# Transposing quantised and normalised rows by DMA instead of on TensorE, in a kernel of fp8-like attention product and vector lookup

## What was changed

Quantised rows of tiles 3 and on, and normalised rows of tiles 2 and on, are transposed by DMAs that the sync engine issues (SBUF to SBUF). Tiles before these are transposed on TensorE as before. For the normalised rows, ScalarE now writes the high f16 part row by row, VectorE the low one, both into the space of the loaded gate matrix, and one DMA transposes the two together (128 x 1024 f16, 256 KB) two steps ahead of its use; the quantised rows are 128 x 512 bf16, 128 KB. The transposed quantised rows have four buffers instead of two, the normalised rows and fetched rows five instead of four. The sync engine's queue issues, in step n, the transpose of tile n+2's normalised rows, that of tile n+5's quantised rows, and the store of tile n-1, in this order, each with the waits for what it needs. On ScalarE the normalisation of tile n+2 stands ahead of the scaling for the quantisation, and on VectorE the low part stands right behind the row number.

```diff
--- before.py
+++ after.py
@@ -50,6 +50,7 @@
     KT = D // P
     NT = B * S // P
     TB = S // P
+    ZR = 5
     NCH = 4
     TC = NT // NCH
     GF = G // P
@@ -81,15 +82,16 @@
         ctx_sb = sb("ctx_sb", [P, NT, D], F32)
         qw = sb("qw", [P, NT, D], BF16)
         qx = sb("qx", [P, 4, D], BF16)
-        qxT = sb("qxT", [P, 2, KT, P], BF16)
+        qxT = sb("qxT", [P, 4, KT, P], BF16)
         val = sb("val", [P, 2, 2, D], F32)
         magic = sb("magic", [P, 2, 2, D], BF16)
-        z2 = sb("z2", [P, 4, D], F32)
-        z2hi = sb("z2hi", [P, 2, KT, P], F16)
-        z2lo = sb("z2lo", [P, 2, KT, P], F16)
+        z2 = sb("z2", [P, ZR, D], F32)
+        z2T = sb("z2T", [P, 2, 2 * KT, P], F16)
+        z2hi, z2lo = z2T[:, :, 0:KT, :], z2T[:, :, KT:2 * KT, :]
         gate_sb = sb("gate_sb", [P, GF + 1, D], F32)
         whi = sb("whi", [P, KT, G], F16)
         wlo = sb("wlo", [P, KT, G], F16)
+        z2_split = gate_sb[:, 0:2, :].bitcast(F16).rearrange("p s (h d) -> p s h d", h=2)
         ident = sb("ident", [P, P], F32)
         ident_bf = sb("ident_bf", [P, P], BF16)
         spread = sb("spread", [P, 3, P], F32)
@@ -199,11 +201,13 @@
         z2_T = sem("z2_T")
         hi_done = sem("hi_done")
         lo_done = sem("lo_done")
+        qx_landed = [sem(f"qx_landed{i}") for i in range(TB)]
+        z2_landed = [sem(f"z2_landed{i}") for i in range(2)]
         scores_done = sem("scores_done")
         top_done = sem("top_done")
         idx_done = sem("idx_done")
         row_done = sem("row_done")
-        gathered = [sem(f"gathered{j}") for j in range(TB)]
+        gathered = [sem(f"gathered{j}") for j in range(ZR)]
         sum_done = sem("sum_done")
         last_sum_done = sem("last_sum_done")
         stored = sem("stored")
@@ -250,6 +254,13 @@
 
         def last_tile(n):
             return n == NT - 1
+
+        PE_QX = 3
+        PE_Z2 = 2
+
+        def qx_landings(t):
+
+            return 16 * sum(u % TB == t % TB for u in range(PE_QX, t + 1))
 
         def ahead(n, k):
 
@@ -287,9 +298,35 @@
             load_gate(1)
             sp.dma_start(gate_sb[0:GR, GF, :], gate_w[GF * P:G, :]).then_inc(gate_loaded[2], 16)
             sp.dma_start(gb[:, :], gate_b.rearrange("(o g) -> o g", o=1).to_broadcast([P, G])).then_inc(gb_loaded, 16)
-            with sp.Fori(0, NT - 1) as n:
+
+            def transpose_qx(t):
+                sp.wait_ge(quant_done, x_quantised(t))
+                if t >= TB:
+                    sp.wait_ge(prod_done, t - TB + 1)
+                sp.dma_start_transpose(qxT[:, t % TB, :, :], qx[:, t % TB, :]).then_inc(qx_landed[t % TB], 16)
+
+            def transpose_z2(n):
+                sp.wait_ge(lo_done, n + 1)
+                sp.wait_ge(scores_done, n - 1)
+                sp.dma_start_transpose(z2T[:, n % 2, :, :],
+                                       z2_split[:, n % 2, :, :].rearrange("p h d -> p (h d)")).then_inc(z2_landed[n % 2], 16)
+
+            def store(n):
                 sp.wait_ge(sum_done, n + 1)
                 sp.dma_start(out_rows[n], x_sb[:, n, :]).then_inc(stored, 16)
+
+            transpose_qx(3)
+            transpose_qx(4)
+
+            def step(n, b, j):
+                if ahead(n, 2):
+                    transpose_z2(n + 2)
+                if ahead(n, 5):
+                    transpose_qx(n + 5)
+                if n:
+                    store(n - 1)
+
+            steps(step)
             for i, (lo, hi) in enumerate(LAST_PIECES):
                 sp.wait_ge(last_sum_done, i + 1)
                 sp.dma_start(out_rows[NT - 1, :, lo:hi], x_sb[:, NT - 1, lo:hi]).then_inc(stored, 16)
@@ -406,13 +443,13 @@
             def gather(n, b, j):
                 pool.wait_ge(row_done, n + 1)
                 pool.indirect_dma_start(
-                    out=z2[:, j, :], out_offset=None, in_=pool_rows,
+                    out=z2[:, n % ZR, :], out_offset=None, in_=pool_rows,
                     in_offset=bass.IndirectOffsetOnAxis(ap=pool_row[:, j:j + 1], axis=0),
-                    bounds_check=(V - 1) * L + LAYER, oob_is_err=False).then_inc(gathered[j], 16)
+                    bounds_check=(V - 1) * L + LAYER, oob_is_err=False).then_inc(gathered[n % ZR], 16)
 
             def add_gathered(n, b, j):
-                pool.wait_ge(gathered[j], 16 * (b + 1))
-                pool.tensor_tensor(x_sb[:, n, :], x_sb[:, n, :], z2[:, j, :], ALU.add).then_inc(sum_done, 1)
+                pool.wait_ge(gathered[n % ZR], 16 * (n // ZR + 1))
+                pool.tensor_tensor(x_sb[:, n, :], x_sb[:, n, :], z2[:, n % ZR, :], ALU.add).then_inc(sum_done, 1)
 
             def step(n, b, j):
                 if last_tile(n):
@@ -428,7 +465,12 @@
                 if ahead(n, 3):
                     coefficients2(n + 3, (j + 3) % 2)
                 if unit:
-                    pool.wait_ge(qx_T, n + 2 + (n >= LAST_STEP - 1))
+                    last_x = max(t for kind, t in unit if kind == "x")
+                    if last_x - TB < PE_QX:
+                        pool.wait_ge(qx_T, last_x - TB + 1)
+                    for kind, t in unit:
+                        if kind == "x" and t - TB >= PE_QX:
+                            pool.wait_ge(qx_landed[t % TB], qx_landings(t - TB))
                     quantise(unit, n + NFIRST, (j + NFIRST) % 2, (j + 5 + (n == LAST_STEP)) % 4,
                              step=n if len(unit) == 2 else None)
                 if 1 <= n < NT - 1:
@@ -471,6 +513,13 @@
                 act.wait_ge(z2_T, n + 1)
                 act.activation(z2hi[:, par, :, :], trans[:, :].rearrange("p (k r) -> p k r", k=KT), ACT.Copy,
                                scale=Z_SCALE).then_inc(hi_done, 1)
+
+            def leading_rows(n, par):
+
+                if n - 2 >= PE_Z2:
+                    act.wait_ge(z2_landed[par], 16 * (n // 2 - 1))
+                act.wait_ge(z2_done, n + 1)
+                act.activation(z2_split[:, par, 0, :], z2[:, n % ZR, :], ACT.Copy, scale=Z_SCALE).then_inc(hi_done, 1)
 
             def gate_leading(k):
                 act.wait_ge(gate_T, k + 1)
@@ -523,32 +572,27 @@
             gate_leading(3)
             first_values(4)
             copy_qxT(1, 1)
-            copy_qxT(2, 0)
+            copy_qxT(2, 2)
             layernorm2(0, 0, 0)
             leading(0, 0)
             first_values(5)
             act.wait_ge(gb_loaded, 16)
             act.wait_ge(bias_scale_done, 1)
             act.activation(gb[:, :], gb[:, :], ACT.Copy, scale=gam[:, 4:5]).then_inc(bias_set, 1)
-            copy_qxT(3, 1)
             layernorm2(1, 1, 1)
             first_values(6)
             leading(1, 1)
 
             def step(n, b, j):
                 unit = unit_of(n)
+                if ahead(n, 2):
+                    if n + 2 >= ZR:
+                        act.wait_ge(sum_done, n + 3 - ZR)
+                    layernorm2(n + 2, (n + 2) % ZR, j % 2)
+                    leading_rows(n + 2, j % 2)
                 if unit:
                     act.wait_ge(quant_done, tiles_through(n + NFIRST - 2))
                     values(unit, (j + NFIRST) % 2)
-                if ahead(n, 4):
-                    copy_qxT(n + 4, j % 2)
-                if ahead(n, 2):
-
-                    if n >= 2:
-                        act.wait_ge(sum_done, n - 1)
-                    layernorm2(n + 2, (j + 2) % 4, j % 2)
-                if ahead(n, 2):
-                    leading(n + 2, j % 2)
 
             steps(step)
 
@@ -608,6 +652,12 @@
                                          z2hi[:, par, :, :], ALU.mult, ALU.subtract).then_inc(lo_done, 1)
 
 
+
+            def rest_rows(n, par):
+
+                dve.wait_ge(hi_done, n + 1)
+                dve.scalar_tensor_tensor(z2_split[:, par, 1, :], z2[:, n % ZR, :], Z_SCALE, z2_split[:, par, 0, :],
+                                         ALU.mult, ALU.subtract).then_inc(lo_done, 1)
 
             def z_max(i, tiles=None):
                 tiles = tiles or range(i * TC, (i + 1) * TC)
@@ -800,6 +850,8 @@
                 dve.tensor_scalar(pool_row[:, j:j + 1], idx8[:, par, 0:1], float(L), float(LAYER),
                                   ALU.mult, ALU.add).then_inc(row_done, 1)
 
+                if ahead(n, 2):
+                    rest_rows(n + 2, par)
                 wait_stats = lambda: dve.wait_ge(st2_done, n + 4)
                 if unit:
                     exponents(n + NFIRST, slot, len(unit))
@@ -811,12 +863,10 @@
                 if ahead(n, 3):
                     dve.wait_ge(coef2_done, n + 2)
                     variance2(n + 3, 1 - par)
-                if ahead(n, 2):
-                    rest(n + 2, par)
                 if last_tile(n):
-                    dve.wait_ge(gathered[j], 16 * (b + 1))
+                    dve.wait_ge(gathered[n % ZR], 16 * (n // ZR + 1))
                     for lo, hi in LAST_PIECES:
-                        dve.tensor_tensor(x_sb[:, n, lo:hi], x_sb[:, n, lo:hi], z2[:, j, lo:hi],
```

(23 more changed lines are left out.)

## The program it belongs to

```python
def _fp8_quant_dequant(x):
    amax = jnp.max(jnp.abs(x))
    scale = FP8_E4M3_MAX / jnp.maximum(amax, EPS)
    q = jnp.clip(x * scale, -FP8_E4M3_MAX, FP8_E4M3_MAX).astype(jnp.float8_e4m3fn)
    return q.astype(jnp.float32) / scale

def _L0_xattn_ref(input, weight, bias):
    return jnp.einsum('bmk,bkn->bmn', _fp8_quant_dequant(input), _fp8_quant_dequant(weight)) + bias

def _L0_ffn_ref(x, gate_w, gate_b, vector_pool):
    scores = jnp.einsum('bsh,vh->bsv', x, gate_w) + gate_b
    max_idx = jnp.argmax(scores, axis=-1)
    safe_idx = jnp.minimum(max_idx, num_vector - 1)
    replacement = vector_pool[safe_idx, LAYER_IDX]
    keep = (max_idx == num_vector)[..., None]
    return jnp.where(keep, x, replacement)

x = x + _L0_xattn_ref(_layernorm(x), ctx_2048, mask_Bx1xS2_ff0)
x = x + _L0_ffn_ref(_layernorm(x), L0_ffn_gate_w, L0_ffn_gate_b, L0_ffn_vector_pool)
```

## The kernel as it stood

| what | value |
|---|---|
| measured time, median of 3 | 202.97 us |
| profiled execution, its time / its span | 202.13 us / 200.3 us |
| PE busy | 143.9 us, 72% of the span |
| DVE busy | 157.8 us, 79% |
| POOL busy | 133.3 us, 67% |
| ACT busy | 69.8 us, 35% |
| share of PE in the chain that ended last | 60% |
| busy time in 120 to 135 us: PE / DVE / POOL / ACT | 15.00 / 13.05 / 13.17 / 6.23 us |
| low f16 part on DVE (L607) | 689 ns each, 16 times |
| high f16 part on ACT (L472) | 597 ns each, 16 times |
| PE idle just before the scores of tiles 14 and 15 | 0.23 and 0.24 us, waiting for the low part |
| gather (L408) from issue to landing | median 3.5 us |

### Its profile

How to read it: one execution, slowest core, us unless ns; L and a number is a source line. 1 busy time by engine, 2 the same in 40 slices (tenths; PEclk the granted TensorE clock), 3 DMA queues, 4 the chain that set the end, 5 groups by cost and what they waited for, 6 DMA issues and landing times.

```text
span 200.3 us, 2418 instructions
## 1 busy us (share of the span) xinstructions
PE 143.9 (72%) x811; PEld 83.8 (42%) x811; DVE 157.8 (79%) x264; ACT 69.8 (35%) x96; POOL 133.3 (67%) x165
## 2 busy tenths in 40 slices
PE   0000005354669689999999999999999999999900
PEld 0000005243233264664665656646646556455500
DVE  1699999899958859989989898898797594673551
ACT  2113308795636162353333423623421314021000
POOL 2416694987484959989888889889888426234440
PEclk9999999958556969999999999999999999999985
DMA  6999999997007600110320311311303222133033
GB/s 217 346 398 386 386 388 289 193 207 135 0 0 109 100 3 0 52 47 10 105 82 23 108 54 52 105 51 56 105 0 110 74 83 56 52 105 105 23 134 105
DMA packets 11529, 24.31 MB, mean 121 GB/s; under 512 B 795, under 2 KB 1051, under 8 KB 11518
## 3 DMA queue, kind: packets, MB, share of 16 engines
q1 hardware_dynamic: 8126, 15.79, 21.6%
q0 software_dynamic: 3392, 8.39, 19.6%
HBM read 19.98 MB, written 4.19 MB: 121 GB/s over the span
## 4 chain that ended last, share of the span: by engine, by line
PE 60%; DVE 21%; DMA 5%; POOL 5%; ACT 4%; issue 2%; SPq 0%; DVEq 0%; POOLq 0%
PE scores L849 16%; PE scores L850 16%; PE scores L851 16%; PE prod L836 7%; DVE cmax L702 4%; PE trans L842 4%; DMA ctx_sb<-in_ctx 4%; DVE stats L693 3%; DVE cmax L617 3%; DVE magic L570 2%; PE trans L830 2%; DMA z<-in_L_ffn_vector_pool,pool_row 2%; DVE magic L562 2%; POOL val L332 1%; DVE val L577 1%
## 5 line engine op out<-in xcount | busy, mean ns | idle before, releaser
L849 PE MATMUL scores<-whi,z2lo 128*128 128x512 f16 (+1 forms) x192 | 66.4, 346 | 0.5 <-DVE z2lo L607 0.5
L850 PE MATMUL scores<-wlo,z2hi 128*128 128x512 f16 (+1 forms) x192 | 66.3, 345 | 0.0
L851 PE MATMUL scores<-whi,z2hi 128*128 128x512 f16 (+1 forms) x192 | 66.1, 344 | 0.0
L408 POOL DMA_INDIRECT z<-in_L_ffn_vector_pool,pool_row x16 | 18.4, 1151 | 26.0 <-DVE pool_row L800 21.4
L607 DVE SCALAR_TENSOR_TENSOR z2lo<-trans,z2hi 128x512 f16<-128x512 f32 x16 | 11.0, 689 | 22.1 <-ACT z2hi L472 22.1
L463 ACT COPY qxT<-trans 128x512 bf16<-128x512 bf16 x16 | 9.4, 586 | 49.2 <-PE trans L830 49.2
L849 PEld LDWEIGHTS scores<-whi,z2lo 128*128 128x128 f16 x192 | 19.0, 99 | 15.8 <-DVE z2lo L607 1.4
L851 PEld LDWEIGHTS scores<-whi,z2hi 128*128 128x128 f16 x192 | 19.0, 99 | 15.8 <-issue 0.6
L864 PE MATMUL prod<-ident,spread 128*128 128x128 f32 x2 | 0.9, 462 | 33.7 <-DVE spread L629 33.7
L850 PEld LDWEIGHTS scores<-wlo,z2hi 128*128 128x128 f16 x192 | 19.1, 99 | 13.8 <-issue 0.3
L798 DVE FIND_INDEX8 idx<-top,sums 128x8 uint32<-128x1251 f32 x16 | 23.3, 1454 | 0.0
(11 more groups left out here) (80 smaller groups left out, 232.4 us busy)
## 6 DMA issues: line engine op xcount, KB each, us to landing
ctx_sb<-in_ctx SPq DMA_DIRECT2D x4, 1024.0 KB, 13.1
x_sb<-in_mask_Bx1xS_ff POOLq DMA_DIRECT2D x4, 1024.0 KB, 14.9
out<-x_sb SPq DMA_DIRECT2D x15, 256.0 KB, 2.0
x_sb<-in_x SPq DMA_DIRECT2D x3, 1024.0 KB, 13.8
gate_sb<-in_L_ffn_gate_w SPq DMA_DIRECT2D x1, 1280.0 KB, 15.1
x_sb<-in_x SPq DMA_DIRECT2D x2, 512.0 KB, 3.9
gate_sb<-in_L_ffn_gate_w SPq DMA_DIRECT2D x1, 1024.0 KB, 14.4
gb<-in_L_ffn_gate_b SPq DMA_DIRECT2D x1, 625.5 KB, 12.7
```

Of the source, the lines that this page charges most:

```text
L408: pool.indirect_dma_start(out=z2[:, j, :], out_offset=None, in_=pool_rows, in_offset=bass.IndirectOffsetOnAxis(ap=pool_row[:, j:j + 1], ax ...
L849: pe.matmul(dst, z2lo[:, par, k, :], whi[:, k, lo:hi], start=k == 0, stop=False)
L850: pe.matmul(dst, z2hi[:, par, k, :], wlo[:, k, lo:hi], start=False, stop=False)
L851: last = pe.matmul(dst, z2hi[:, par, k, :], whi[:, k, lo:hi], start=False, stop=k == KT - 1)
```

## Expected

TensorE was the limit, with GpSimd's loop and the DMA loops close behind. Gains of 0.25 us in ten steps and 0.4 in three gave 202.97 - 2.5 - 1.2 = 199.3 us, range 195.5 to 210.

## Timing with the edit

Slower: a run takes 4.0% more time than it did.

The changed kernel takes 211.37 us (median of 4 runs, 209.37 to 212.72); the kernel before takes 202.72 us. The ratio is 1.040, with a 95% interval of 1.029 to 1.051. Ratios leave out slow runs, here the one of 212.72 us, while the medians hold all runs. The forecast was 199.3 us. The profiled execution after took 209.37 us and has a span of 207.6 us, 7.3 us more than the 200.3 before.

What follows compares the result with a forecast made beforehand.

Steps and rivals of the forecast that it cites:

- TensorE is the limit before: From the first score tile to the last TensorE sets the time, one step lasting 7.90 us.
- the 7.24 us of the forecast: TensorE's own work in a step once both sets of transposes, 0.22 and 0.44 us, are off it.
- D: Time from issue to landing of a transposing DMA, put at 4 us, twice a plain 256 KB store.
- a loop of two steps: Row numbers, low part, transposing DMA, then scores of tile n+2: 7.5 us a step with a 4 us landing.
- a loop of three: Sync queue, transpose behind the store that awaits GpSimd's add, then scores: 7.65 us a step with a 4 us landing.
- the term in front, 12.0: Time in us from a step's product to the end of the add that its store waits for, from the old trace.
- The sum: 202.97 - 2.5 - 1.2 = 199.3 us, from 0.25 us gained in ten steps and 0.4 in the following three.
- GpSimd's own pace: GpSimd's loop from gather to add, with a 0.2 us gap: about 7.5 us in the ten steps that still quantise.
- The first and the last tiles: No term for the first; about nothing gained in the last step, low-part waits being exchanged for the DMA wait.
- The way to the other side: Transposes queue behind stores and gathers, landing in 6 us: three-step loop 8.3 us, kernel about 209; slower by over 1% 0.38.

## Looking back

### Why the prediction was wrong

The main cause of the measured slowdown is that the scores now wait for the landing of a 256 KB transposing DMA at the end of a chain through VectorE, GpSimd and the sync engine's queue. With each landing awaited one step later than in the change (the scores computed are those of the tile before) and all work and all DMAs kept, the kernel took 200.3 us instead of 211.4. The second cause is the low f16 part (the remainder of the normalised rows beside their high f16 part) on VectorE: cut to 8 columns it gave 204.6 us, and both edits together 195.75 us. Without both, the kernel is 7.0 us faster than the one before (202.7). What each cause costs depends on the other: the low part 200.3 - 195.75 = 4.5 us when TensorE doesn't wait for the DMA, and 211.4 - 204.6 = 6.8 when it does; the wait 204.6 - 195.75 = 8.9 us with the short low part, and 211.4 - 200.3 = 11.1 with the whole one. That -7.0 + 4.5 + 11.1 gives the measured 8.6 us is so by construction and no test of the split. The kernel before varied between 201.8 and 202.7 us from one set of runs to the next, and the changed one from 209.4 to 212.7 us within its own, so each term is good to 1 or 2 us.

The 11.1 us are not all in the steady steps. In the profiled executions the two kernels differ by 9.5 us: 3.1 us in the step with the first tile that comes by DMA, 3.1 in the eight steps after it, 0.7 in the next two, 3.5 between the last product and the end, less 0.8 before all of them. In the kernel that awaits each landing a step later the first of these tiles is needed a step later and the last one never, so a kernel with right scores would not get all of it.

Point by point, against the forecast of 199.3 us:

- *TensorE is the limit before, and the change takes 0.66 us of transposes off each step.* Right as to the work: its busy time fell by 7.8 us, a step in which it waited for nothing took the 7.24 us of the forecast (the products of tiles 5 and 6 start at 91.21 and 98.45), and the kernel with neither cause was 7.0 us faster.
- *The transposing DMA takes about 4 us to land, twice a plain store.* Close: the median was 4.3 us, from 3.9 to 5.6. The forecast did not fail on this term's typical size. Its highest values do cost: a transpose issued at 171.11 us took 5.63 us, and the scores behind it waited 1.51 us; for one issued at 154.81, which took 5.29, they waited 0.23.
- *With D for the DMA's time to land, a loop of two steps lasts 4.6 (to the issue of the transpose) + D + 6.35 (the scores), and a loop of three 12.0 (to the end of GpSimd's add) + 0.6 (the store's issue) + D + 6.35, so 7.5 and 7.65 us a step.* The form of the loops was right and the term in front, 12.0, was the step that failed. It took the place of the low part in time from the old trace (0.69 us right behind the row number) and left GpSimd's end at 12.0 us. In the trace after, the low part takes up to 1.67 us, and it now stands ahead of the quantisation's instructions on VectorE, for whose shifted values GpSimd waits (6.5 us in all, where it was 1.0). GpSimd's add ends 13.7 us after the score maximum starts, which it does within 0.2 us of the product (138.33 - 124.61), and the three-step loop measured 25.09 us, not 22.95: 1.7 us of it from this term, 0.3 from the DMA and 0.2 from the scores, which makes 8.36 us a step instead of 7.65. Over the eight steps from tile 5 to tile 13 that is 67.67 us against 61.2.
- *VectorE was not taken as a limit.* The sum named TensorE, GpSimd and the DMA loops only. VectorE had 0.4 to 0.9 us of idle time in a quantising step before, just ahead of the low part. With the wait for the DMA moved a step later its pace was 8.18 us, more than the 7.90 of the whole step before: the low part took 0.93 us there in place of 0.69, and the first instruction of the quantisation 1.56 in place of 0.84, which is the larger part. So with this order of VectorE's work a faster DMA alone would not have made most of the ten steps that quantise shorter than before.
- *GpSimd's own pace was put at 7.5 us.* A step took 7.73 us in the kernel with both causes removed, 0.32 of it GpSimd's wait for VectorE: the smaller error.
- *The first and the last tiles were given nothing.* Tile 2 is the first to come by DMA. Its low part stands behind the row number of tile 0 on VectorE, its transpose was issued at 80.8 us, and TensorE waited 3.5 us for it and lost 3.0 us to the old pace in that one step. At the end, where no product stands between the scores of two tiles, the kernel lost another 1.9 us.
- *The way to the other side, D of 6 us through queueing behind stores and gathers, and 209 us.* The direction and nearly the time were met by luck, by another way: D stayed at 4.3. By the forecast's own terms D of 6 us gives 8.5 us a step in the loop of two, the longer one, and some 210 us. With the store moved a step back in the queue, so that no transpose waited behind it, a step in the middle fell from 8.33 to 7.78 us, yet the kernel still took 211.3 us; in the profile two falls of TensorE's clock and a longer end stood against the gain.

Why the low part became slow is seen beside GpSimd's add (timelines of VectorE and GpSimd in the kernel after; start us, length us):

```profile
111.26 0.81 DVE L659 SCALAR_TENSOR_TENSOR gate_sb<-z,gate_sb 128x512 f16<-128x512 f32 x1
...
119.82 1.67 DVE L659 SCALAR_TENSOR_TENSOR gate_sb<-z,gate_sb 128x512 f16<-128x512 f32 x1
```

```profile
111.48 1.72 POOL L452 TENSOR_TENSOR x_sb<-x_sb,z 128x512 f32<-128x512 f32 x1
...
119.67 1.27 POOL L452 TENSOR_TENSOR x_sb<-x_sb,z 128x512 f32<-128x512 f32 x1
```

Where the add starts first (119.67), the low part takes 1.67 us; where the low part starts first (111.26), the add takes 1.72 us instead of 1.27. So it is in all eight steps in which the two overlap: four low parts of 1.40 to 1.67 us, and four adds of 1.71 or 1.72. In the last four steps, away from any add, the low part takes 0.68 us. One waits for the other, as far as these lengths show. Before, the low part read one operand from PSUM, took 657 to 692 ns each of its 16 times, and came after an idle gap:

```profile
128.99 0.69 DVE L607 SCALAR_TENSOR_TENSOR z2lo<-trans,z2hi 128x512 f16<-128x512 f32 x1 [0.81 <-ACT z2hi L472]
```

The Trainium skill, page "SBUF — State Buffer", section "SBUF: two separate sides", says that VectorE and GpSimd share one pair of SBUF ports as an exclusive lock, and that a VectorE instruction with two SBUF inputs takes part in it against a GpSimd instruction that reads SBUF. The two pairs of lengths above agree with it: one behind the other, at 0.68 and 1.27 us, they would end at 121.62 and 113.21 us, and they ended at 121.49 and 113.20. The change turned an instruction with one SBUF input into one with two and moved it from an idle gap to the time of the add.

What stays open: how much of the short low part's gain comes from the lock and how much from the instruction's own 0.69 us, as the run took both away at once (0.26 to 0.42 us of the instruction were left); and what the whole low part would cost at its old place at the end of VectorE's step, which no run tried.

### What to carry to other kernels

When work is moved off the busiest engine, walk round every closed chain that the new path makes, with each engine's new order in it, and give the next two busiest engines a sum of their own; a DMA's landing time is a term of such a chain unless the consumer has a whole tile more to wait. Here one more tile of distance was worth 11 us, of which the profiles put 3.1 in the eight steady steps and the most at the first tile and the end; halving the DMA's size was worth only 4. The Trainium skill, page "DMA: Bandwidth & Descriptors", section "Rules for kernel authors", advises to issue a DMA early and wait on it late; the runs agree, with 211.4 us against 200.3 where each landing is awaited a step later. Before an operand moves from PSUM to SBUF, look what GpSimd does at that time. And split such a change: the quantised rows alone by DMA gave 200.2 us, 1.2% faster than before, while the whole was 4% slower.

### What the runs showed that had not been expected

- Size matters little for a transposing DMA here: the 256 KB one of the normalised rows landed in 4.3 us (median), the same one at 128 KB in 3.5, and the 128 KB one of the quantised rows in 2.4. Each held the sync engine for 1.19 to 1.3 us at its issue, where a plain store holds it for 0.34.
- The transposes raised the number of DMA packets from 11,529 to 33,385, of which 22,651 are under 512 bytes, and the mean DMA share in the middle of the kernel (90 to 150 us) from 0.20 to 0.47. The gather's median time to landing between 100 and 140 us rose from 3.7 to 4.7 us.
- Waits of TensorE can cost a second time through its clock. In the kernel with the short low part, after waits of 3.55 and 2.36 us, the granted clock fell to 0.5 of full speed, the lower of the two levels (1.2 GHz), in the scores that followed, which then took 8.06 instead of 6.38 us: 1.7 us more, each time. In the profiled execution of the changed kernel a wait of 3.50 us at the same place left the clock at 1.00, and so did one of 2.45 us in the kernel that transposes only the high half. The changed kernel's other three executions, 210.3 to 212.7 us, had a mean clock of 0.91 where this one had 0.93, so the 209.4 us of the profile are likely the change at its best; that such falls make up the difference is not shown.
- The first instruction of the quantisation on VectorE (128 x 1024, 16 bit) took 1.54 us in the kernel with only the quantised rows by DMA, where it starts at 109.65, during GpSimd's add (109.38 to 110.65). Before, the same instruction took 0.84 us where it began when the add was nearly over (133.27, the add from 132.29 to 133.55), and 1.22 where it began earlier in it (93.80, the add from 93.19 to 94.46). In the kernel that awaits each landing a step later it took 1.56 us, beside an add again (120.05, the add from 119.35 to 121.06).
